# Keys' offsets and squared norms by one- and two-column products on TensorE, in place of VectorE's sums over inner blocks

**Trace summary.** The page is one execution under the profiler, slowest core; times in us unless marked ns, Lnnn a source line. Parts: engine busy times, 40 slices in busy tenths (PEclk is TensorE's granted clock), DMA queues, the critical chain, the costliest instruction groups (busy, mean ns, idle before and its releaser), DMA issues.

```text
span 4032.7 us, 60527 instructions; the slowest of 8 cores (4024.1 to 4032.7 us)
## 1 busy us (share of the span) xinstructions
PE 3938.9 (98%) x18634; PEld 1801.4 (45%) x18634; DVE 2177.2 (54%) x3468; ACT 1389.3 (34%) x2505; POOL 234.2 (6%) x339
## 2 busy tenths in 40 slices
PE   7899999999999999999999999999999999999998
PEld 3444444444444444444444444444444444444443
DVE  5376555655555655555555445464645455464645
ACT  5465243433323350505141232323232323323231
POOL 0000000000010001010101040000000000000000
PEclk9899999999999999999999999999999999999999
DMA  8645454454546657475656654455353645454551
GB/s 208 184 185 169 150 173 155 159 157 151 162 150 143 154 144 206 143 190 168 164 187 165 211 156 162 132 149 169 118 178 108 189 114 182 121 176 127 168 148 68
DMA packets 302578, 639.39 MB, mean 159 GB/s; under 512 B 143296, under 2 KB 161728, under 8 KB 298176
## 3 DMA queue, kind: packets, MB, share of 16 engines
q1 hardware_dynamic: 256112, 476.12, 40.9%
q0 software_dynamic: 46160, 159.40, 12.6%
HBM read 472.92 MB, written 162.53 MB: 158 GB/s over the span
## 4 chain that ended last, share of the span: by engine, by line
PE 94%; DVE 2%; DMA 2%; issue 1%; ACT 1%; DVEq 0%; ACTq 0%; SPq 0%; POOL 0%; POOLq 0%
PE xw L862 22%; PE pvk L656 5%; PE pvk L629 5%; PE xw L932 4%; PE yv L913 4%; PE xw L878 4%; PE yv L894 4%; PE xw L903 4%; PE xw L922 4%; PE yv L886 4%; PE xw L765 3%; PE yv L755 3%; PE xw L738 3%; PE xw L800 3%; PE xw L789 3%; PE yv L780 3%
## 5 line engine op out<-in xcount | busy, mean ns | idle before, releaser
L862 PE MATMUL xw<-v,p 128*128 128x512 bf16 x4096 | 891.2, 379 | 0.0
L862 PEld LDWEIGHTS xw<-v,p 128*128 128x128 bf16 x4096 | 400.9, 98 | 481.3
L1434 DVE TENSOR_TENSOR xw<-xw,s 128x512 f32<-128x512 f32 x352 | 246.1, 699 | 430.9 <-PE xw L932 315.2
L1108 ACT ACTIVATE yv<-xw 128x512 f32<-128x512 f32 x352 | 204.9, 582 | 528.8 <-PE xw L878 228.6
L1428 DVE TENSOR_TENSOR yv<-xw,s 128x512 f32<-128x512 f32 x352 | 244.4, 694 | 234.1 <-PE xw L789 198.8
L1649 DVE SCALAR_TENSOR_TENSOR hact<-xw,silu 128x512 bf16<-128x512 f32 x192 | 132.8, 692 | 323.7 <-ACT silu L1257 323.6
L1451 DVE TENSOR_TENSOR acc<-acc,p 128x1024 f32<-128x1024 f32 x248 | 301.6, 1216 | 10.7 <-ACT p L1119 6.1
L1100 ACT ACTIVATE s<-yv 128x512 f32<-128x512 f32 x352 | 210.1, 597 | 184.8 <-PE yv L990 81.4
L1251 ACT ACTIVATE silu<-yv 128x512 bf16<-128x512 f32 x192 | 114.7, 597 | 368.0 <-PE yv L886 368.0
L629 PE MATMUL pvk<-wv,xq 128*128 128x512 bf16 x1024 | 232.9, 385 | 3.0 <-DVE v L1328 3.0
L656 PE MATMUL pvk<-xq,mt 128*128 128x512 bf16 x960 | 210.7, 379 | 1.1 <-ACT mt L1192 1.1
(11 more groups left out here) (186 smaller groups left out, 5362.2 us busy)
## 6 DMA issues: line engine op xcount, KB each, us to landing
ring<-wc_d SPq DMA_DIRECT2D x192, 512.0 KB, 4.5
ring<-wc_d SPq DMA_DIRECT2D x192, 384.0 KB, 3.6
ring<-kc_d SPq DMA_DIRECT2D x128, 512.0 KB, 4.8
ring<-kc_d SPq DMA_DIRECT2D x128, 384.0 KB, 3.5
tt<-t SPq DMA_DIRECT2D x64, 512.0 KB, 5.1
z_d<-tt POOLq DMA_DIRECT2D x64, 512.0 KB, 3.6
tt<-z_d SPq DMA_DIRECT2D x64, 512.0 KB, 4.4
out<-tt POOLq DMA_DIRECT2D x64, 512.0 KB, 3.2
```

The source lines that it names most:

```text
L862: ins = e.matmul(out=xw[j % 2][:, hf * 512:(hf + 1) * 512], lhsT=p[:, ti * 1024 + j * 128:ti * 1024 + (j + 1) * 128], rhs=v[:, ti * 1024 + ...
L1434: e.tensor_tensor(out=pw[i], in0=px[i], in1=s5[i][:], op=ALU.add).then_inc(wb_set, 1)
```

**Timings so far.**

- median of three: 4035.24 us
- the three: 4035.24, 4753.93, 4031.64 us
- the profiled execution: 4034.25 us, span 4032.7 us on its slowest core
- PE busy: 3938.9 us, 98%
- DVE busy: 2177.2 us, 54%
- ACT busy: 1389.3 us, 34%
- chain of work that ended last: PE 94%, DVE 2%, DMA 2%
- L656, products of the keys: 210.7 us busy, mean 379 ns, idle before them 1.1 us
- L1368, input times `uvec` added on DVE, 128x512 f32: x112, median 746 ns
- L669 / L670, products with a column of ones: x64 at 163 ns / x128 at 250 ns

**Computes.**

```python
def attention(t, W_qkv, b_qkv):          # t: 16 x 4096 x 1024
    qkv = einsum('bnd,ed->bne', t, W_qkv) + b_qkv
    Q, K, V = qkv[..., :1024], qkv[..., 1024:2048], qkv[..., 2048:]
    return einsum('bqk,bkv->bqv', softmax(einsum('bqd,bkd->bqk', Q, K) / 32), V)

def ffn(x):                              # weights are int32 / 127, hidden 3072
    return einsum('bsh,dh->bsd', silu(x @ wg.T) * (x @ wu.T), wd)

x = x + layernorm(attention(layernorm(x)))
x = x + layernorm(ffn(layernorm(x)))
```

**Modification.** The offsets are no longer summed on VectorE. After the eight key blocks of a group, TensorE takes the input blocks (128x128, bf16) as weights and two columns as the moving side: `uvec` split into a high and a low bf16 part (`uhl`). Eight inner blocks accumulate in PSUM for each 128 tokens, so that a group has 32 two-column products. The squares are no longer summed on VectorE either: `sqb` grows from two to eight buffers, and TensorE multiplies each 128x128 piece of the squares by a column of ones, accumulating in PSUM; these 32 one-column products stand behind the first key block of the next group (before: behind the fourth). From the second group on, ScalarE's squares wait for the one-column products of the group before. VectorE keeps `dve_ksum` and, per sequence, three small operations in place of one that make `betas`. Over both sequences there are 16 groups: 1,024 small products in bf16 stand where 64 bf16 and 64 float32 ones stood.

```diff
--- before.py
+++ after.py
@@ -88,6 +88,9 @@
     bqkb = sb("bqkb", [128, 16], BF16)
     wvec = sb("wvec", [128, 8], F32)
     uvec = sb("uvec", [128, 8], F32)
+    udif = sb("udif", [128, 8], F32)
+    uhl = sb("uhl", [128, 16], BF16)
+    bet2 = sb("bet2", [128, 32], F32)
     c0 = sb("c0", [128, 1], F32)
     betas = sb("betas", [128, 32], F32)
     norms = sb("norms", [128, 32], F32)
@@ -107,9 +110,7 @@
 
 
     with contextlib.ExitStack() as al:
-        sqb = [sb(f"sqb{i}", [128, 512], BF16, al) for i in range(2)]
-        accs = [sb(f"accs{i}", [128, 512], BF16, al) for i in range(2)]
-        accb = [sb(f"accb{i}", [128, 512], F32, al) for i in range(2)]
+        sqb = [sb(f"sqb{i}", [128, 512], BF16, al) for i in range(8)]
     tt = [sb(f"tt{i}", [128, 1024], F32) for i in range(3)]
     xn2 = [sb(f"xn2_{i}", [128, 1024], BF16) for i in range(2)]
 
@@ -264,7 +265,7 @@
     k_mm, k_ev, k_sq = sem("k_mm"), sem("k_ev"), sem("k_sq")
     ks_set = sem("ks_set")
     kc_st = [sem(f"kc_st{i}") for i in range(2)]
-    sq_add, bt_add, stat_mm = sem("sq_add"), sem("bt_add"), sem("stat_mm")
+    uh_set, bt_mm, b2_set, stat_mm = sem("uh_set"), sem("bt_mm"), sem("b2_set"), sem("stat_mm")
     nrm_ln, nrm_ex, bet_set, ub_set, cm_set = sem("nrm_ln"), sem("nrm_ex"), sem("bet_set"), sem("ub_set"), sem("cm_set")
     cb_set, cm_mm, gs_set, kb_set = sem("cb_set"), sem("cm_mm"), sem("gs_set"), sem("kb_set")
 
@@ -404,11 +405,11 @@
             else:
                 done = 1 if o == 4 else o - 1
                 e.wait_ge(k_mm, 8 * done)
-                e.wait_ge(bt_add, 8 * done)
+                e.wait_ge(bt_mm, done)
                 e.wait_ge(v_mm, 28)
         elif o >= 2:
             e.wait_ge(k_mm, s * 64 + 8 * (o - 1))
-            e.wait_ge(bt_add, s * 64 + 8 * (o - 1))
+            e.wait_ge(bt_mm, s * 8 + o - 1)
         else:
             e.wait_ge(p3_mm, 64)
         if s > 0:
@@ -656,19 +657,32 @@
                 ins = e.matmul(out=pk_of(ee), lhsT=mt[:, c * 1024 + ee * 128:c * 1024 + (ee + 1) * 128],
                                rhs=xk_of(s, o)[:, c * 512:(c + 1) * 512], start=(c == 0), stop=(c == 7))
             ins.then_inc(k_mm, 1)
-            if ee == 3 and o > 0:
+            if ee == 0 and o > 0:
                 pe_stats(e, s, o - 1)
-
-    def pe_stats(e, s, o):
-        e.wait_ge(sq_add, s * 64 + 8 * o + 8)
-        e.wait_ge(bt_add, s * 64 + 8 * o + 8)
+        pe_offsets(e, s, o)
+
+    def pe_offsets(e, s, o):
+
+        if s == 0 and o == 0:
+            e.wait_ge(uh_set, 4)
         if o == 0 and s > 0:
             e.wait_ge(z_set, s * NT)
         for j in range(4):
             t = 4 * KORD[o] + j
-            e.matmul(out=pst[:, t:t + 1], lhsT=accs[o % 2][:, j * 128:(j + 1) * 128], rhs=one_b[:], start=True, stop=True)
-            ins = e.matmul(out=pst[:, 32 + t:33 + t], lhsT=accb[o % 2][:, j * 128:(j + 1) * 128], rhs=one_f[:],
-                           start=True, stop=True)
+            for c in range(8):
+                ins = e.matmul(out=pst[:, 64 + 2 * t:66 + 2 * t],
+                               lhsT=xk_of(s, o)[:, c * 512 + j * 128:c * 512 + (j + 1) * 128],
+                               rhs=uhl[:, 2 * c:2 * c + 2], start=(c == 0), stop=(c == 7))
+        ins.then_inc(bt_mm, 1)
+
+    def pe_stats(e, s, o):
+
+        e.wait_ge(k_sq, s * 64 + 8 * o + 8)
+        for j in range(4):
+            t = 4 * KORD[o] + j
+            for ee in range(8):
+                ins = e.matmul(out=pst[:, t:t + 1], lhsT=sqb[ee][:, j * 128:(j + 1) * 128], rhs=one_b[:],
+                               start=(ee == 0), stop=(ee == 7))
         ins.then_inc(stat_mm, 1)
 
     def pe_vecs(e):
@@ -1161,9 +1175,9 @@
                 dst = stag_of(m).rearrange("d r q k -> d q r k")[:, Q11 + 2 * half:Q21 + 2 * half + 1:3, :, c * 128:(c + 1) * 128]
                 e.activation(out=dst, in_=pk_of(ee).rearrange("d (a r k) -> d a r k", a=2, r=2),
                              func=AF.Identity, bias=wvec[:, ee:ee + 1]).then_inc(k_ev, 1)
-                if 8 * o + ee >= 2:
-                    e.wait_ge(sq_add, k - 1)
-                e.activation(out=sqb[ee % 2][:], in_=pk_of(ee), func=AF.Square,
+                if o > 0:
+                    e.wait_ge(stat_mm, s * 8 + o)
+                e.activation(out=sqb[ee][:], in_=pk_of(ee), func=AF.Square,
                              bias=wvec[:, ee:ee + 1]).then_inc(k_sq, 1)
 
     def act_program(e):
@@ -1342,46 +1356,33 @@
         e.tensor_tensor(out=b[:, :, QS4, :], in0=b[:, :, Q12, :], in1=b[:, :, QS2, :], op=ALU.subtract).then_inc(ks_set, 1)
 
     def dve_keys(e, s, o):
-        g = KORD[o]
-        m = s * 8 + o
-        if s == 0 and o == 2:
-            e.wait_ge(xh_ld, 16)
-        elif s > 0 or o >= 2:
-            e.wait_ge(xq_ld[g % 2], 16 * xq_load(s, "k", g))
-        else:
-            e.wait_ge(vec_ev, 3)
-            e.wait_ge(x_placed, 28)
         if o == 0 and s > 0:
             for i in range(3):
                 e.wait_ge(z_st[i], 16 * ((s * NT - i + 2) // 3))
-        if o >= 2:
-            e.wait_ge(stat_mm, m - 1)
-        sq, bt = accs[o % 2], accb[o % 2]
-        for c in range(8):
-            k = 8 * m + c
-            src = xk_of(s, o)[:, c * 512:(c + 1) * 512]
-            if c == 0:
-                e.tensor_scalar(out=bt[:], in0=src, scalar1=uvec[:, 0:1], scalar2=None,
-                                op0=ALU.mult).then_inc(bt_add, 1)
-            else:
-                e.wait_ge(bt_add, k)
-                e.scalar_tensor_tensor(out=bt[:], in0=src, scalar=uvec[:, c:c + 1],
-                                       in1=bt[:], op0=ALU.mult, op1=ALU.add).then_inc(bt_add, 1)
-            e.wait_ge(k_sq, k + 1)
-            if c == 0:
-                e.tensor_copy(out=sq[:], in_=sqb[0][:]).then_inc(sq_add, 1)
-            else:
-                e.wait_ge(sq_add, k)
-                e.tensor_tensor(out=sq[:], in0=sq[:], in1=sqb[c % 2][:], op=ALU.add).then_inc(sq_add, 1)
-            if c == 5:
-                dve_ksum(e, s, o, 0)
-            elif c == 7:
-                dve_ksum(e, s, o, 1)
+        dve_ksum(e, s, o, 0)
+        dve_ksum(e, s, o, 1)
+
+    def dve_uhl(e):
+
+        hi, lo = uhl[:, 0:16:2], uhl[:, 1:16:2]
+        e.wait_ge(vec_ev, 3)
+        e.tensor_copy(out=hi, in_=uvec[:]).then_inc(uh_set, 1)
+        e.wait_ge(uh_set, 1)
+        e.tensor_copy(out=udif[:], in_=hi).then_inc(uh_set, 1)
+        e.wait_ge(uh_set, 2)
+        e.tensor_tensor(out=udif[:], in0=uvec[:], in1=udif[:], op=ALU.subtract).then_inc(uh_set, 1)
+        e.wait_ge(uh_set, 3)
+        e.tensor_copy(out=lo, in_=udif[:]).then_inc(uh_set, 1)
 
     def dve_bias(e, s):
         e.wait_ge(nrm_ln, s + 1)
-        e.tensor_scalar(out=betas[:], in0=pst[:, 32:64], scalar1=c0[:], scalar2=ISQ,
-                        op0=ALU.add, op1=ALU.mult).then_inc(bet_set, 1)
+        e.wait_ge(bt_mm, (s + 1) * 8)
+        b2 = pst[:, 64:128].rearrange("d (t q) -> d t q", q=2)
+        e.tensor_scalar(out=bet2[:], in0=b2[:, :, 1], scalar1=c0[:], scalar2=None, op0=ALU.add).then_inc(b2_set, 1)
+        e.wait_ge(b2_set, 2 * s + 1)
+        e.tensor_tensor(out=bet2[:], in0=b2[:, :, 0], in1=bet2[:], op=ALU.add).then_inc(b2_set, 1)
+        e.wait_ge(b2_set, 2 * s + 2)
+        e.tensor_scalar(out=betas[:], in0=bet2[:], scalar1=ISQ, scalar2=None, op0=ALU.mult).then_inc(bet_set, 1)
 
     def dve_bound(e, s):
         e.wait_ge(bet_set, s + 1)
@@ -1599,6 +1600,8 @@
                                             scalar2=bqk[:, ee:ee + 1], op0=ALU.mult, op1=ALU.add).then_inc(bqw_set, 1)
                     if i >= 4:
                         dve_values(e, 0, (i - 4) // 4, i % 4)
+            if s == 0:
+                dve_uhl(e)
             for o in range(8):
                 if s > 0 and o < 7:
                     for j in range(4):
```

**Estimate beforehand.** The prediction took TensorE's issue to bound the kernel where the change acts: 28 us of small products added less 16 us of old batches removed, net +12 us. It forecast 4044 us, between 4032 and 4054.

**Outcome.** New time over old: 1.003, so close to no change.

| | before | after |
|---|---|---|
| median of all runs | 4033.75 us | 4042.01 us |
| median of the undisturbed runs | 4032.36 us | 4041.77 us |
| span of the profiled execution, slowest core | 4032.7 us | 4040.2 us |
| PE busy | 3938.9 us | 3944.7 us |
| DVE busy | 2177.2 us | 2052.7 us |

The ratio of the mean times is 1.003, with a 95% interval of 1.0019 to 1.0041: slower by some 9 us between the medians (a ratio of 1.0023), a small loss, but one clear of noise. Runs with one die clearly slowed are in the first row only; one after run of 4078.84 us, whose second die was a little slow, is still counted and lifts the ratio of the means.

The account below looks back on a forecast made before the run.

Parts of the forecast that it names:

- a sum of +12 us: On TensorE over 16 groups: 1,024 small products added at 28 us, sixteen old batches of ones removed at 16 us.
- VectorE's sums lie off the path, so taking them away gives nothing back: First sequence's keys: TensorE is busy for all of 97.00 us, VectorE for 73.31, so removing VectorE's sums should gain nothing.
- The old batch cost 0.99 us, 16 us in all: Second sequence's keys: starts 7.90 us apart across the batch, less 6.91, give 0.99 us; sixteen batches are 16 us.
- A small product costs 27 ns: TensorE's added products: 64 of the same form took 1.75 us at half clock, 27 ns each; 1,024 cost 28 us.
- The doubt: TensorE's small products: if their spacing halved at full clock, 1,024 would cost 14 us and the net would be -2 us.
- one pair of starts, 30 ns apart at full clock: Old batch on TensorE: a one-column product stands 30 ns ahead of the float32 one, suggesting spacing hardly follows the clock.
- A second column adds next to nothing: TensorE's offset products: two moving columns in place of one should add next to nothing to each product's cost.
- The new waits stay small: Group's squares are due some 3.8 us after its last key product; ScalarE needs two passes and has about 20% idle.
- Slower by over 2%, if weight loads in a row do not overlap, 97 ns each: TensorE's small products: 1,024 loads at 97 ns cost 99 us, less 16, ending at 4118 us; slower by over 2%: 0.03.

**Why the prediction was right.**

The forecast was 4044 us with a range of 4032 to 4054, from a sum of +12 us. The median was 4042.01 us, and the rise 9.4 us (from 4032.36 to 4041.77 us). The main cause of the loss is TensorE's issue. In the stages that make the keys it has no idle time but for 1.1 us at the start of the first sequence's keys and 3.0 us at the start of the second's values, before as after. In these stages 1,024 small bf16 products at 25.1 ns each (25.7 us) took the place of 16 batches of four bf16 and four float32 products at 0.997 us each (15.9 us): +9.8 us, and +9.8 us by the groups too (29.23 in place of 28.62 us, sixteen times). With every small product issued twice, the kernel took 4068.09 us, 26.1 us more, which is once more the same price.

The step from the sum to the forecast has a gap. The sum's +12 us on the recorded 4035.24 us is 4047 us; the forecast of 4044 us lies 3 us below it, and the prediction gives no reason. That brought it nearer to the result by luck. Both values lie in the range.

- *VectorE's sums lie off the path, so taking them away gives nothing back.* Right, and shown: with the sums cut to their first term, and TensorE's products as before, the ratio was 0.9995 (0.9984 to 1.0005), and the key stage 133.2 us as before. The sign to read was the pair of busy times in the stretch, TensorE 97.00 of 97.00 us and VectorE 73.31.
- *The old batch cost 0.99 us, 16 us in all.* Right, with 0.997 us by the records. It was taken from the spacing of the large products on either side of the batch, not from the lengths of the small ones. Those lengths would have misled: 0.163 us and 0.250 us for each of the records, which overlap.
- *A small product costs 27 ns.* Close, and a little high: 25.1 ns at full clock. The price came from a row of the same form at a granted clock of 0.50 (the 1.2 GHz level). The doubt was whether the spacing halves at 2.4 GHz, which would have made the change a gain of 2 us; the prediction leaned against it on one pair of starts, 30 ns apart at full clock. It does not halve: the spacing went from 27.3 to 25.1 ns. This is the term that was mis-sized, 28 us in place of 25.7, and nearly the whole distance from +12 to +9.8. The Trainium skill, "TensorE: Matmul & The Clock Gate", section "Back-to-back issue gap", gives an issue floor of about 25 ns for products of 1 to 64 columns at 2.4 GHz. By that rule, an estimate, the 1,024 products would cost 25.6 us, and the trace agrees, with 25.1 ns for one column as for two.
- *A second column adds next to nothing.* Right: 0.80 us for 32 products of either kind.
- *The new waits stay small.* Right in the outcome, with a margin smaller than forecast. The prediction had the squares due 3.8 us after the last key product; within a sequence the products of ones come behind the offsets and one key block, 0.80 + 1.73 = 2.53 us after the first offset product. ScalarE's two passes still fit, as the kernel after shows:

```profile
238.86 0.94 PE L673 MATMUL pst<-uhl,tq 128*128 128x2 bf16 x32
239.12 0.69 ACT L1176 ACTIVATE stag<-pvk,wvec 128x512 bf16<-128x512 f32 x1 [0.46 <-PE pvk L657]
...
239.71 0.68 ACT L1180 ACTIVATE sqb<-pvk,wvec 128x512 bf16<-128x512 f32 x1
...
241.39 0.94 PE L684 MATMUL pst<-one_b,sqb 128*128 128x1 bf16 x32
```

The last square of the group ended at 240.39, 1.00 us before the first product of ones that needed it, and in no group of cores 0 and 5 is it less. TensorE shows no idle time between the batches and the large products. Nor does a wait of ScalarE for the ones show up, as its bias pass covers them. With the products issued twice the time rose by their price alone, so neither wait nor interruption carries a part.

- *Slower by over 2%, if weight loads in a row do not overlap, 97 ns each.* It did not come. The length of a load in the records is 95 to 98 ns after, too, while 32 of them start within 0.80 us: they overlap.

The prediction's sum took the two parts of the change together; apart they differ. The offsets alone left the time as it was (4031.62 us, ratio 0.9994; key stage 132.4 in place of 133.2 us), as they bring 32 bf16 products and take away four float32 ones of 0.22 us each. The squares bring 32 products and take away four bf16 ones, worth 0.10 us. Alone they cost +0.70 us per group (29.32 in place of 28.62 us), a little more than both parts together (29.23 us), and the kernel with them alone took 4045.78 us, a ratio of 1.0034. All of the loss is that of the squares.

**What to carry to other kernels.**

Where one engine is busy without a gap, a transfer of work to it is priced by its issue spacing alone, and work taken from the others counts as nothing until the busy one is seen waiting. Price each part of a change by itself: here one of two parts was free and the other carried the whole loss. And price products by the spacing of starts, not by their lengths.

**What the runs showed of the hardware.**

- A one-column float32 product against 128x128 weights costs as much as nine bf16 ones: 0.22 us (starts at 1224.75 and 1224.97, in the kernel with the squares alone on TensorE) beside 0.025 us. So four float32 products had outweighed the 32 bf16 ones that replaced them. The Trainium skill, "TensorE: Matmul & The Clock Gate", section "Weight-path perf modes — Fast Weight Load (FWL) and DoubleRow", says that the fast load of weights is on for 128 columns of a type other than float32; the lengths of the loads, 187 to 192 ns in float32 and 95 to 98 ns in bf16, go the same way. Those lengths are not the load's alone, as most bf16 loads that stand among the float32 products of the kernel before show 181 ns. No run here parts the load's share from that of the float32 arithmetic.
- The spacing of small bf16 products hardly follows the clock: 27.3 ns at a granted clock of 0.50 (64 products in 1.75 us), 25.1 ns at 1.00.
- Small products between large ones cost no transition: the batches of 32 and of 64 both come to 25.1 ns a product (0.804 and 1.604 us), measured from the first small product to the large one behind them. With batches of 64 the granted clock was 1.00 from 196 to 345 us and from 1200 to 1428 us, through the keys.
